# More unread TensorE products in the attention stages, ahead of the x3 turning, and ahead of the first local scores

**Profile.** One profiled execution on the slowest core, in us unless ns is written; L12 is line 12 of the kernel. 1 busy time (PEld: TensorE's weight loads), 2 busy tenths in 40 slices (PEclk: granted clock), 3 DMA queues, 4 the chain that ended last, 5 costly groups with the idle time before them and its releaser, 6 DMA issues.

```text
span 396.8 us, 8833 instructions
## 1 busy us (share of the span) xinstructions
PE 273.5 (69%) x2992; PEld 199.8 (50%) x2992; DVE 277.6 (70%) x1308; ACT 162.0 (41%) x306; POOL 194.4 (49%) x267
## 2 busy tenths in 40 slices
PE   2555686678486548998947749679668759688742
PEld 1334464556374414998425538568547636553211
DVE  1267887777662396611188499999999999456776
ACT  2113464556354103432116647537647543231450
POOL 6004677779696017775235256457457535112002
PEclk9999955555555557999968565665686686878976
DMA  8633256532001102453300000000000000000001
GB/s 238 185 86 94 68 191 200 155 100 51 28 28 34 48 0 64 131 181 115 129 0 1 2 1 2 2 2 1 0 0 0 0 0 1 2 0 2 0 0 53
DMA packets 21492, 21.76 MB, mean 55 GB/s; under 512 B 4687, under 2 KB 16569, under 8 KB 21331
## 3 DMA queue, kind: packets, MB, share of 16 engines
q1 hardware_dynamic: 20435, 19.44, 16.3%
q0 software_dynamic: 1024, 1.89, 1.6%
HBM read 14.64 MB, written 6.90 MB: 54 GB/s over the span
## 4 chain that ended last, share of the span: by engine, by line
DVE 44%; PE 27%; issue 10%; DMA 9%; ACT 4%; POOL 4%; SPq 1%; DVEq 0%; POOLq 0%; ACTq 0%
DVE hT L1774 12%; DVE best L1772 9%; PE bank L940 4%; DVE max L1459 4%; PE bank L953 4%; DMA q_dram<-low_q 3%; PE bank L776 3%; PE bank L737 3%; DMA wa<-pack_a 2%; DMA qT<-q_dram 2%; PE bank L706 2%; DVE h_max L1883 1%; DVE parts_all L1628 1%; PE bank L824 1%; PE bank L883 1%
## 5 line engine op out<-in xcount | busy, mean ns | idle before, releaser
L528 POOL TENSOR_TENSOR parts_all<-probs_all 128x512 bf16<-128x512 f32 (+1 forms) x32 | 32.6, 1040 | 29.7 <-ACT probs_all L1204 29.2
L1459 DVE TENSOR_REDUCE max<-bank 128x4 bf16<-128x512 f32 (+1 forms) x64 | 34.6, 585 | 15.6 <-PE bank L783 15.4
L1774 DVE MATCH_REPLACE8 hT<-best,hT 128x96 f32<-128x96 f32 x192 | 44.0, 242 | 0.0
L706 PE MATMUL bank<-ones_bf,ident_bf 128*128 128x512 bf16 x141 | 40.8, 448 | 0.7 <-ACT x2b L1262 0.7
L776 PE MATMUL bank<-qT,kT 32*128 32x128 bf16 (+1 forms) x256 | 20.1, 303 | 25.8 <-DVE max L1459 18.4
L528 POOL TENSOR_TENSOR parts_all<-probs_odd 128x512 bf16<-128x512 f32 (+1 forms) x32 | 32.5, 1041 | 6.8 <-ACT probs_odd L1204 6.7
L1772 DVE MAX8 best<-hT 128x8 f32<-128x96 f32 x192 | 33.0, 243 | 0.1
L579 POOL TENSOR_TENSOR rstd<-var,neg_half 128x4 f32<-128x4 f32 x8 | 8.2, 1028 | 46.5 <-DVE var L1692 46.5
L1052 PE MATMUL bank<-wa,kept 128*96 128x128 f32 x64 | 12.5, 360 | 25.1 <-DVE kept L1784 25.1
L776 PEld LDWEIGHTS bank<-qT,kT 32*128 32x128 bf16 (+1 forms) x256 | 12.6, 145 | 32.5 <-issue 26.2
L1204 ACT ACTIVATE probs_odd<-bank 128x512 f32<-128x512 f32 (+1 forms) x32 | 17.3, 590 | 26.8 <-PE bank L776 26.8
(11 more groups left out here) (317 smaller groups left out, 772.3 us busy)
## 6 DMA issues: line engine op xcount, KB each, us to landing
w_in<-w SPq DMA_DIRECT2D x16, 256.0 KB, 2.9
qT<-q_dram SPq DMA_DIRECT2D x8, 256.0 KB, 2.7
wb<-pack_b SPq DMA_DIRECT2D x1, 1405.5 KB, 5.9
q_dram<-high_q SPq DMA_DIRECT2D x16, 64.0 KB
kT<-k_dram SPq DMA_DIRECT2D x4, 256.0 KB, 2.9
y_dram<-x3T_all SPq DMA_DIRECT2D x2, 512.0 KB, 6.0
xb_dram<-x_all SPq DMA_DIRECT2D x16, 64.0 KB, 1.6
got_all<-y_dram SPq DMA_DIRECT2D x2, 512.0 KB, 4.3
```

Of the source, the lines that this page charges most:

```text
L528: g.tensor_tensor(p_low[p][j][0:job.K], probs[p][j][0:job.K], p_high[p][j][0:job.K], ALU.subtract).then_inc(S("probs_ready"), 1)
L706: mm(bank[unread][:], ident_bf[:], ones_bf[:].rearrange("p (n w) -> p n w", n=1).broadcast_to([P, 4, P]), start=True, stop=True)
L1459: v.tensor_reduce(maxes[p][:, :, 32 * j + MAXROW], bank[j % 2][:, 0:G * job.K].rearrange("q (g k) -> q g k", g=G), AX.X, ALU.max).then_inc ...
L1774: step = v.match_replace(work[p][:, i, :], best[p][:, r, i, :], src[:, i, :], TAKEN)
```

**Timings so far.**

| what | value |
|---|---|
| time, median of three runs | 403.86 us |
| the profiled execution: time, span | 398.97 us, 396.8 us |
| mean granted clock of TensorE | 0.724 |
| TensorE matmuls busy | 273.5 us (69%) |
| VectorE busy | 277.6 us (70%) |
| chain that ended last: VectorE, TensorE, DMA | 44%, 27%, 9% of the span |

**Task.**

```python
# layer 0: self attention (16 heads of 8), then attention to 77 context rows
energy = jnp.einsum('bqhd,bkhd->bhqk', q, k)
attn = jax.nn.softmax(energy / jnp.sqrt(jnp.float32(D)), axis=-1)
out = jnp.einsum('bhqk,bkhd->bqhd', attn, v).reshape(B, S, D)
...
x = _layernorm(x + _L0_attn_ref(x, ...)); x = _layernorm(x + _L0_xattn_ref(x, ctx_1024, ctx_1024, ...))
x = _layernorm(x + _L0_ffn_ref(x, ...))          # top-2 of 8 experts; its result is x3
# layer 1: local attention, per head, over the 64 tokens up to the own one, of which the nearest 32 count
dist = jnp.sqrt((diff * diff * metric).sum(-1) + 1e-08)
neg, loc = jax.lax.top_k(-dist, k_act)
context = jnp.einsum('btk,btkd->btd', infl, nv)
```

**Modification.** A new function issues 14 products of 224 bf16 columns in each stage that has a job `x`, after the last scores and ahead of `weigh(x, 0, 0)`. They go to the columns of bank 6 that no sum uses, and wait for the same `summed` semaphore that the weighing waits for. The 44 products ahead of x3 become 62, and 12 products of 512 columns are put between the projections of the first local window and its scores.

```diff
+            def warm_beside_sums(job, count):
+
+                if job.i:
+                    pe.wait_ge(S("summed"), JOBS[job.i - 1].done(0))
+                free = 512 - 2 * HEADS * (HD + 1)
+                for _ in range(count):
+                    mm(bank[SUMS[0]][:, 512 - free:512], ident_bf[:],
+                       ones_bf[:].rearrange("p (n w) -> p n w", n=1)[:, :, 0:free // 2].broadcast_to([P, 2, free // 2]),
+                       start=True, stop=True)
+
             def weigh(job, p, j0):
...
                 scores(x, 1, 0, y, 1, 2)
                 if x:
+                    warm_beside_sums(x, 14)
                     weigh(x, 0, 0)
...
-            keep_warm(0, 44)
+            keep_warm(0, 62)
...
                 if not first:
                     pe.wait_ge(S("score_ready"), b * 2)
+                if first:
+                    keep_warm(2, 12)
                 wait_apart(pe, "qs_ready", b * 2 + 2)
```

**Predicted.** The prediction took the chain that ended last to run through TensorE at the lower clock in attention. Attention 0, x3 -2.2 and local scores +0.3 us gave about 402, set at 401.5 us if the clock holds better; range 392 to 412 us.

**Outcome.** New time over old: 1.0092, so slower.

The kernel takes 406.88 us after the change (median of 20 runs, 403.52 to 412.26) and 403.92 us before it (median of 20 runs, 400.14 to 408.73). The ratio is 1.0092, with a 95% interval of 1.0066 to 1.0118. The forecast was 401.5 us, faster; the time lies inside the forecast range of 392 to 412 us, and on its other side.

The account below looks back on a forecast made before the run.

Parts of the forecast that it names:

- the attention term of the sum: Attention stages: 14 products cost some 10 to 20 us, returned clock nearly cancels it; 0 with a spread of 8 us.
- Half of each stage's TensorE time: Attention: about 5.5 us of each stage's chain is TensorE at 0.50; full clock, expected in over half of later stages, returns 2.5 us.
- the waits of 3 us for maxima and DMA: Attention stages: these waits remain and should drop the clock again; no separate size given.
- the forecast of -2.2 us: At x3: 18 products fill 3.8 us of idle time; turning and first key products save 2.4 us, about 2.2 reaching sig.
- +0.3 us, between -1.9 and +2: First local scores: 12 products take 2.6 or 5.1 us, 1.19 us is free, scores behind save up to 1.9 us.
- The strongest way to the other side: Attention: clock stays at 0.50, 14 products cost 2.6 us in six or seven stages, about 415 us; slower overall given 0.33.
- The price of a product: TensorE at 0.50: 0.43 us per 512 columns, 0.19 us per 224; 14 of these 2.6 us, or 1.3 at full clock.

**Why the prediction was wrong.**

**The main cause of the measured 0.9% is the 14 products in each attention stage, and the place where they stand.** They run ahead of the weighing and the turning of the row maxima, which are on the chain that sets the end. In the profile after the change they make up 16.1 us of that chain between 20 and 150 us. With these products alone the kernel took 408.2 us beside 404.4 us. With the same products a few instructions earlier, where TensorE waits for the row maxima anyway, it took 403.7 us beside 403.8 us. With twice as many at the change's own place it took 419.1 us beside 403.8 us. The 12 products ahead of the first local scores cost something too, 1.2 us in the profiles.

**The step that failed is the attention term of the sum.** The prediction had some 10 to 20 us of cost and a return of the same size, so 0 with a spread of 8 us; it came to +3.8 us by the medians. The cost was right: 16.1 us on the chain, in six stages at 2.5 to 2.7 us, close to the price at the lower clock. The return was put too high. Added up over the chain from 20 us to the routing (the first work behind all attention), TensorE's pieces without the new products were 48 to 51 us in the three profiles of kernels that have none in attention, and 38 us in the two that have them there, so 10 to 13 us came back, where the new products took 16 and 19 us. The pieces of everything else were 70 to 75 us in all five, so nothing more came back there. The difference is what the routing shows: it started 5.5 us later, as the mean of two profiles against the mean of three.

Half of each stage's TensorE time was to be given back in over half of the stages; yet the clock fell again to 0.50 from 90 to 100 us and again from 110 us on. That it would fall again in the waits of 3 us for maxima and DMA was said, and was right: TensorE had waited 3.29 us for row maxima up to 88.87 us. The Trainium skill, "TensorE: Matmul & The Clock Gate", section "HAM oscillation — how this bites in real kernels", describes such a loop, in which a wait in every pass lets the engine fall back to the lower clock; the trace agrees, with 0.84, 0.50 and 0.67 granted in three neighbouring windows of 10 us around that wait.

**A higher mean clock did not make the kernel faster.** With the products in the wait, TensorE's other pieces of the chain up to the routing were 40 us in place of 48 to 51 us, but the new products still made up 8 us of it, so the two nearly cancel, and the time stayed the same. The mean granted clock was 0.732 to 0.781 in 12 runs there, where 21 of 34 runs of the kernel before had 0.714 to 0.733; the other 13 runs of before had 0.846 to 0.865 and were no faster either. TensorE's waits for the row maxima, which come from VectorE, hardly changed: 24.3 us between 20 and 150 us after the change and 23.0 us before.

**At x3 the forecast of -2.2 us was wrong, in the step that passed nearly all that the first half of x3 saves on to the `sig` chain.** (`sig` is made of sums over both halves of x3; the queries of the local attention follow from it.) Eighteen more products did delay nothing, and the first turning and key products did halve in the profile after the change (1.98 us for the key products, 3.73 us before). But VectorE delivers the second half of x3 4.8 us after the first, and `sig` needs both. After the change TensorE had waited 1.48 us for the second half, its key products ran at the lower clock (3.67 us), and the chain went through them. In the profile of before it went through the slow first half, while the second met the full clock (1.98 us). From the start of VectorE's last step on the first half to `sig` it was 12.8 us after the change, 12.6 us with the 18 products alone and 12.5 us before, so the first half's saving did not arrive. With the x3 part alone the kernel took 404.5 us beside 404.4 us: nothing gained and nothing seen lost. That the 18 products make the second half slow is not shown: its key products took 3.78 us in one profile with the old 44 products ahead of x3, and 1.98 us in one with 62.

**At the local scores +0.3 us, between -1.9 and +2, was mis-sized: it is +1.2 us in the profiles.** The 12 products took 4.0 us, between the 2.6 us at full clock and the 5.1 us at the lower one. The scores behind them then took a little over half as long, near the forecast, but started about 3 us late. The step from the last query coefficients to the second half of the maximum search grew from 5.8 to 7.0 us. The local loop after it did not shorten: it took 172.1 us with the products and 171.6 us without, and VectorE was busy for 150 us of either, so the clock of TensorE was not its limit. With this part alone the kernel took 406.5 us beside 404.4 us, 1.0105 (1.0029 to 1.0181).

**The strongest way to the other side** was said to be a clock that stays at 0.50 in attention, with 2.6 us paid in six or seven stages, at 415 us. The payment came true, in six stages; the clock did not stay down, and what it gave back kept the time at 406.9 us. The price of a product was right: 62 products of 512 columns took 13.54 us at full clock, 0.218 us each, and 0.43 us each at the lower one. The Trainium skill, the same page, section "Wait — 56ns, not 53.3ns?", has 215.7 and 426.7 ns for them; the trace agrees.

What stays open: the three parts alone come to +3.8, +0.1 and +2.2 us by their medians, 6.1 us together, while the whole change came to +3.0 us. With 6 to 12 runs each, and executions of one kernel up to 11 us apart, this may be spread alone, or the parts may help one another; no run tells these apart.

**What to carry to other kernels.**

Unread products that keep the clock up are free only where TensorE waits for something else. Put them in the wait itself, ahead of the instruction that waits, and read from the chain how much of them still appears there: here it was 7.9 us even so, and the kernel only broke even. Ahead of work on the chain they are work on the chain, and a higher granted clock is no gain until the chain's own pieces get shorter by more than was put in. When a stage comes in halves, look which half the next step waits for, and what the engine does between them.

**What the runs showed that was not expected.**

- The kernel before has two kinds of executions. In 34 runs of it, 13 had a mean granted clock of 0.846 to 0.865 and 21 one of 0.714 to 0.733. The higher clock bought nothing: the medians are 404.7 us and 403.8 us. No trace is of the first kind, so where that clock was held is open. None of the 50 runs of kernels with products in the attention stages was of that kind; their highest mean is 0.796. So the change raised the mean clock only beside the lower kind of before.
- The same instructions up to the routing took 140.5, 142.6 and 144.3 us in three executions, so a profile of each kernel alone can mislead by 4 us; 20 runs gave an interval of half a per cent.
- Moving the 14 products from ahead of the first weighing to behind the turning of the maxima at the start of a stage, so past the weighing and the turning, changed the time from 408.2 to 412.8 us. Why it cost that much more is open. The idle time of TensorE in a stage lies ahead of its last scores, and not behind the turning, where scores are ready at once in the cross stages.
